# Another order on SyncE and VectorE ahead of the attention products of a macaron block

### Which function is being tuned?

```python
def _L0_attn_ref(x, w_qkv, w_proj, b_proj):
    ...
    qkv = (x @ w_qkv.T).reshape(B, N, 3, C)
    q, k, v = (qkv[:, :, 0], qkv[:, :, 1], qkv[:, :, 2])
    ...
    q = jax.nn.relu(to_heads(q))
    k = jax.nn.relu(to_heads(k))
    v = to_heads(v)
    v_pad = jnp.pad(v, ((0, 0), (0, 0), (0, 1), (0, 0)), constant_values=PAD_VAL)
    vk = jnp.einsum('bhen,bhdn->bhed', v_pad, k)
    out = jnp.einsum('bhed,bhdn->bhen', vk, q)
    out = out[:, :, :-1] / (out[:, :, -1:] + EPS)
    out = out.reshape(B, C, N).transpose(0, 2, 1)
    return out @ w_proj.T + b_proj

def _L0_ffn_ref(x, w_gate_up, w_proj):
    ...
    wq_gu = ternary_quant(w_gate_up)
    gu = jnp.einsum('bsd,hd->bsh', x, wq_gu)
    gate, up = jnp.split(gu, 2, axis=-1)
    h = jax.nn.silu(gate) * up
    hn = rms_norm(h)
    wq_p = ternary_quant(w_proj)
    return jnp.einsum('bsh,dh->bsd', hn, wq_p)
x = L0_attn_x
x = x + 0.5 * _L0_ffn_ref(_layernorm(x, axis=-1), L0_ffn_w_gate_up, L0_ffn_w_proj)
x = x + _L0_attn_ref(_layernorm(x, axis=-1), L0_attn_w_qkv, L0_attn_w_proj, L0_attn_b_proj)
x = x + 0.5 * _L0_ffn_ref(_layernorm(x, axis=-1), L0_ffn_w_gate_up, L0_ffn_w_proj)
return x
```

### Which lines change?

SyncE turns the second pair's input forms (`turn_forms(4, 1)`) ahead of tile 14's hidden products (`turn_h(14)`), where it turned them behind. On VectorE, in quarter 3 of tile 13, the statistics of token tile 3 and tile 13's mean square stand ahead of the low half of the weight forms, the shifts of token tiles 1 and 3 follow in that quarter instead of in quarter 0 of tile 14, and the sums of the second pair's forms move from quarter 2 of tile 14 to quarter 0 of tile 15. The semaphore that counts turned weight forms becomes two, one for even and one for odd pairs; the slots of the pairs are the same as before, written as a table.

```diff
+PAIR_SLOT = (6, 6, 7, 7, 7, 7)
...
+def same_slot_before(n):
+
+    return max(k for k in range(n) if PAIR_SLOT[k] == PAIR_SLOT[n])
...
-            return slot(6 if n < 2 else 7).bitcast(F16)[:, 0:2 * WIDE].rearrange("p (r n) -> p r n", r=2)
+            return slot(PAIR_SLOT[n]).bitcast(F16)[:, 0:2 * WIDE].rearrange("p (r n) -> p r n", r=2)
...
-        pairT_here = sem("pairT_here")
+        pairT_here = [sem(f"pairT_here{i}") for i in range(2)]
...
-                if i > EARLY:
+                if i > EARLY and i < LAYER - 1:
                     turn_h(i - 1)
...
             turn_forms(4, 1)
+            turn_h(LAYER - 2)
...
-                    act.wait_ge(pairT_here, 32 * n)
+                    k = same_slot_before(n)
+                    act.wait_ge(pairT_here[k % 2], 32 * (k // 2 + 1))
...
-                    dve.wait_ge(pairT_here, 64 if i == 14 else 32 * WEIGHT_PAIRS)
+                    for k in range(2):
+                        dve.wait_ge(pairT_here[k], 32 if i == 14 else 96)
...
+                if (i, q) == (13, 3):
+                    ln_stats(4, 3)
+                    mean_squares(13)
                 for n in pairs_cut(i)[q // 2:q // 2 + 1]:
                     if q % 2:
                         pair_low(n)
                     else:
                         pair_sums(n)
-                if (i, q) in ((12, 1), (12, 2), (13, 2), (13, 3)):
-                    ln_stats(4, {(12, 1): 0, (12, 2): 2, (13, 2): 1, (13, 3): 3}[i, q])
-                if (i, q) in ((12, 3), (14, 0)):
+                if (i, q) in ((12, 1), (12, 2), (13, 2)):
+                    ln_stats(4, {(12, 1): 0, (12, 2): 2, (13, 2): 1}[i, q])
+                if (i, q) in ((12, 3), (13, 3)):
                     for t in (0, 2) if i == 12 else (1, 3):
                         turn_shift(4, t)
-                if (i, q) in ((13, 1), (14, 2)):
-                    forms_sums(4, i - 13)
+                if (i, q) in ((13, 1), (15, 0)):
+                    forms_sums(4, (i - 13) // 2)
...
-                mean_squares(i)
+                if i != 13:
+                    mean_squares(i)
```

More of the change, by code:

```diff
@@ L704, in turn_pair @@
                     sp.dma_start_transpose(place.rearrange("p o k m -> p (o k) m"), w_cut(n)[:, r, :])\
-                      .then_inc(pairT_here, 16)
+                      .then_inc(pairT_here[n % 2], 16)
             def load_unit(u):
@@ L2119, in product @@
                     pe.wait_ge(formT_here[s], 32 * (b + 1))
-                    pe.wait_ge(pairT_here, 32 * DC)
+                    for k in range(2):
+                        pe.wait_ge(pairT_here[k], 16 * DC)
                 elif p == 1:
-                    pe.wait_ge(pairT_here, 32 * WEIGHT_PAIRS)
+                    for k in range(2):
+                        pe.wait_ge(pairT_here[k], 16 * WEIGHT_PAIRS)
                 if p in (1, 2, 7):
```

### What did one profiled run look like?

How to read it: one execution, slowest core, us unless ns; L and a number is a source line. 1 busy time by engine, 2 the same in 40 slices (tenths; PEclk the granted TensorE clock), 3 DMA queues, 4 the chain that set the end, 5 groups by cost and what they waited for, 6 DMA issues and landing times. The chain is left out here.

```text
span 865.1 us, 13381 instructions
## 1 busy us (share of the span) xinstructions
PE 843.8 (98%) x4877; PEld 405.3 (47%) x4942; DVE 597.4 (69%) x1120; ACT 479.6 (55%) x902; POOL 74.6 (9%) x123
## 2 busy tenths in 40 slices
PE   6999999999999999899999999999999999999998
PEld 5644444444444444364646464444444444444445
DVE  7999997924597666575787868576667666764451
ACT  7986667536654455564666545355545454544460
POOL 2211001201011010000101011000000000000000
PEclk9999999999999999999999999999999999999999
DMA  9999408995868879771223135432543424343346
GB/s 258 187 171 137 78 1 167 215 226 165 181 198 208 164 156 201 158 132 22 56 32 65 23 102 222 137 71 45 110 88 69 95 62 94 62 95 68 84 81 146
DMA packets 264240, 104.48 MB, mean 121 GB/s; under 512 B 248560, under 2 KB 251376, under 8 KB 262128
## 3 DMA queue, kind: packets, MB, share of 16 engines
q1 hardware_dynamic: 254048, 74.80, 45.1%
q0 software_dynamic: 6176, 21.50, 9.0%
q10 hardware_dynamic: 3952, 7.34, 2.7%
HBM read 33.82 MB, written 12.58 MB: 54 GB/s over the span
## 5 line engine op out<-in xcount | busy, mean ns | idle before, releaser
L2013 PE MATMUL proj_ps<-down_w,slots 128*128 128x512 bf16 x502 | 111.4, 379 | 0.6 <-issue 0.2
L1410 DVE SCALAR_TENSOR_TENSOR slots<-slots,inv 128x512 f16<-128x512 f32 x124 | 90.7, 743 | 5.8 <-ACT slots L974 5.6
L974 ACT ACTIVATE slots<-slots,inv 128x512 f16<-128x512 f32 x124 | 86.0, 711 | 13.5 <-POOL inv L826 8.9
L1397 DVE SCALAR_TENSOR_TENSOR slots<-up_ps,silu 128x512 f32<-128x512 f32 x61 | 42.0, 688 | 64.7 <-ACT silu L953 40.8
L1994 PE MATMUL gate_ps<-gu_w,xT 128*128 128x512 bf16 (+1 forms) x386 | 81.8, 353 | 2.7 <-ACT silu L953 2.3
L1994 PE MATMUL up_ps<-gu_w,xT 128*128 128x512 bf16 (+1 forms) x382 | 81.4, 352 | 1.1 <-DVE slots L1397 0.6
L2013 PEld LDWEIGHTS proj_ps<-down_w,slots 128*128 128x128 f16 x512 | 49.9, 98 | 60.9 <-DVE xs L1419 0.8
L963 ACT ACTIVATE o_buf<-slots 128x512 f32<-128x512 f32 x72 | 45.2, 628 | 51.4 <-DVE slots L1397 50.8
L821 POOL TENSOR_TENSOR few<-few 128x1 f32<-128x1 f32 x48 | 32.4, 674 | 282.4 <-DVE few L1367 274.9
L2013 PE MATMUL gate_ps<-down_w,slots 128*128 128x512 bf16 x250 | 55.9, 379 | 0.3
L1994 PEld LDWEIGHTS gate_ps<-gu_w,xT 128*128 128x128 f16 x392 | 35.9, 98 | 42.8 <-ACT silu L953 3.9
(11 more groups left out here) (277 smaller groups left out, 1562.3 us busy)
## 6 DMA issues: line engine op xcount, KB each, us to landing
gu_kept<-gu_w POOLq DMA_DIRECT2D x4, 1024.0 KB, 4.7
gu_forms_kept<-att_w POOLq DMA_DIRECT2D x4, 1024.0 KB, 6.6
gu_w<-gu_kept POOLq DMA_DIRECT2D x4, 1024.0 KB, 6.3
att_w<-gu_forms_kept POOLq DMA_DIRECT2D x4, 1024.0 KB, 12.1
out_dram<-xs SPq DMA_DIRECT2D x15, 256.0 KB, 2.0
xs<-in_L_attn_x_dram SPq DMA_DIRECT2D x3, 1024.0 KB, 8.9
aw<-in_L_attn_w_qkv_dram ACTq DMA_DIRECT2D x12, 256.0 KB, 2.9
slots<-in_L_ffn_w_gate_up_dram ACTq DMA_DIRECT2D x5, 512.0 KB, 6.9
```

The lines of the kernel that those rows point to most:

```text
L974: nc.scalar.activation(h_halves(i)[:, 0, q * 512:(q + 1) * 512], h_rows(i, q), ACT.Copy, scale=inv[:, i % 8:i % 8 + 1]).then_inc(hi_done, 1)
L1397: nc.vector.scalar_tensor_tensor(out=h_rows(i, q), in0=bank(up_ps, j), scalar=gu_out(i), in1=silu_rows(j), op0=ALU.mult, op1=ALU.mult).the ...
L1410: nc.vector.scalar_tensor_tensor(out=h_halves(i)[:, 1, q * 512:(q + 1) * 512], in0=h_rows(i, q), scalar=inv[:, i % 8:i % 8 + 1], in1=h_hal ...
L2013: mm = nc.tensor.matmul(proj_bank(i), h_turned(i)[:, r, j, :], down_w[:, j, :], start=(r + j == 0), stop=(r == 1 and j == HC - 1))
```

### How fast was the old version?

| what | value |
| --- | --- |
| time, median of 3 runs | 866.1 us (864.06 to 878.07) |
| the profiled execution, its time | 867.0 us |
| its span | 865.1 us |
| TensorE matmul busy | 843.8 us (98%) |
| VectorE busy | 597.4 us (69%) |
| ScalarE busy | 479.6 us (55%) |
| mean granted TensorE clock | 0.996 |
| granted TensorE clock, 360 to 365 us / 365 to 370 us | 0.77 / 0.89 |

### What was predicted before the run?

TensorE, busy for 98% of the span, was taken as the bound. Savings of 3.9 us (forms) and 1.0 us (silu wait), 4.9 us from 866.1, gave 861.2, taken as 862.0 us, range 857.5 to 867.0.

### Faster or slower?

Change in run time: +0.62%.

The changed kernel takes 871.25 us (median of 22 runs), the kernel before 865.97 us (22 runs). The ratio is 1.0062, with a 95% interval of 1.0042 to 1.0081: slower by 0.6%, some 5.4 us, where 862.0 us had been forecast.

The account below looks back on a forecast made before the run.

Parts of the forecast that it names:

- The products of tile 14, now later, are read only after block 0's products, so they have room.: Tile 14's hidden products, turned by SyncE after the second pair's forms: the later turn was counted as costing nothing.
- the second pair's forms can be turned from 353.85, when VectorE has their low half: SyncE's turn of the second pair's forms: could go from 353.85 and, taking 6.23 us, be ready at 360.08.
- the forecast's margin: Ahead of the second pair's products: forms ready at 360.08, TensorE through at 360.21, a thin 0.13 us.
- 3.9 us from the forms (2.16 us of pause and 1.74 us of slow matmuls behind it): TensorE at the second pair's first products: forms turned first remove the gap and the slow matmuls, 3.9 us less.
- 1.0 us, half of TensorE's wait for ScalarE's silu in tile 14: Tile 14: earlier mean square and moved sums let SyncE's and ScalarE's later work come sooner, 1.0 of 2.0 us.
- VectorE's sums in tile 15 have room: VectorE's sums of forms, 1.67 us, leave tile 14 and reappear in tile 15, where it has room.
- The slower side as it was named: Sums delay tile 15's hidden products by 1.67 us and forms land late behind a busy DMA: 867.8 us.

### Why was the prediction wrong?

The forecast was 862.0 us, between 857.5 and 867.0; the changed kernel took 871.25, and was slower than before.

**The main cause.** SyncE works through one queue in order. Tile 14's hidden products, moved behind the second pair's input forms, now stand in that queue while TensorE is already in the attention products, ahead of the loads of the last two output weight units. These loads (of the weights of the attention's output projection) go out at 366.27 and 368.73 instead of 361.78 and 363.74, ScalarE waits 4.33 and 1.19 us for them with an eviction in its queue behind, and TensorE idles for 4.37 us and then runs slow: the stretch from the last products ahead of that pause to the group of 24 matmuls behind it took 13.74 us where the kernel before took 6.51, which is 7.23 us more. With SyncE's order put back and all else of the change kept, the kernel took 865.18 us (ratio to before 1.0004, interval 0.9987 to 1.0021); with SyncE's order alone put into the kernel before, 869.27 us (1.0054, 1.0038 to 1.0070); and with the forms still first but the unit loads ahead of tile 14's products, 864.94 us (1.0007, 0.9986 to 1.0029). Part of the lateness in these times is TensorE's own longer pause in tile 15; what tells the kernels apart is where the first of the two loads stands against the first product of the second pair of forms. In the three kernels with the wait it goes out 4.10 to 4.24 us behind that product, in the three without (before, SyncE's order put back, unit loads ahead) 0.59 to 0.75 us ahead of it.

**The step that failed: "The products of tile 14, now later, are read only after block 0's products, so they have room."** The forecast put the cost of turning these products later at nothing; it measured 7.23 us. The products themselves had room: their project starts at 391.74 with no wait. But what stood behind them in the queue had none. The prediction asked who reads the moved work and not who is queued behind it. Before, the turn of tile 14's products stood from 351.09 to 356.05, of which the forms, ready at 353.85, could have used the last 2.2 us; moved behind the forms it takes 5.29 us of a stretch that has no slack. There was a place with slack: in the changed kernel SyncE is idle until 355.64, while by the kernel's waits the turns of units 12 and 13, with the two loads behind them, could have gone from 348.70, when tile 15's last up products were done (the conversions were done at 348.48). They took some 4.5 us. That order was not run.

**That the second pair's forms can be turned from 353.85, when VectorE has their low half: wrong in its time, right in its effect for another reason.** The turn of the second pair's forms waits for more than VectorE's low half. SyncE's waits in the changed kernel from 345 to 375 us (us in total, times, longest):

```profile
SPq L660 <- PE proj_ps L2026: 6.0, 1, 6.0
SPq L659 <- ACT x_buf L1125: 4.7, 1, 4.7
```

It waits for the project of tile 13, which still reads the buffer that the forms go into; in the changed kernel that project runs from 348.54 to 355.61 and the turn starts at 355.64, 1.8 us later than forecast. With SyncE's order alone the project ends sooner and the turn starts at 353.43. The Trainium skill, page "DMA: Bandwidth & Descriptors", section "Anatomy of one DMA — SWDGE (gpsimd) path", says that DMA engines do not wait on semaphores and that the issuing sequencer does so ahead of the dispatch; the trace agrees for SyncE, as the turn of tile 14's products, issued at 351.09 before, stood behind that wait and the forms' turn until 359.46. Had the function that turns the forms been read for all its waits, the idle time of SyncE would have been seen. The pause of 2.16 us ahead of the second pair's products did go, in the changed kernel and with SyncE's order alone. That was not the forecast's margin: the end of the same project also lets TensorE's attention products begin, so the turn starts some 0.2 us behind them (355.64 against 355.44, and 353.43 against 353.24 with the order alone) and lands while they go through the first pair's forms.

**3.9 us from the forms (2.16 us of pause and 1.74 us of slow matmuls behind it): reached in the profiled execution, too much as a forecast for the median.** Between the two profiled executions this stretch became 3.82 us shorter. But the 1.74 us came from one execution with a mean granted clock of 0.996. Of the 19 executions of before that ran beside the experiments, ten had a mean clock of 1.000, so they can hardly have lost 1.74 us there. With SyncE's order put back, a pause of 1.59 us at the same place left no slow matmuls: six took 1.47 us. What most executions could gain was the pause.

**1.0 us, half of TensorE's wait for ScalarE's silu in tile 14: removed in full, and taken back.** Tile 14 became 2.03 us shorter, more than forecast. But in tile 15 VectorE's first product waits (5.07 us in the changed kernel, 4.60 before) for the weight forms of the last pair to be turned, as it overwrites their buffer. In all six kernels SyncE issues that turn 24.7 to 25.1 us after tile 14's first product, however fast tile 14 is: 308.99 and 333.69 before, 309.46 and 334.20 after. TensorE only comes sooner to the same wait, 2.69 us in place of 0.60, and in the changed kernel's profiled execution the matmuls behind it ran slow (2.89 and 2.63 us for eight where 1.89 is usual). So the stretch in tile 15 gave 3.43 us back. It was forecast that SyncE's and ScalarE's later work in tile 14 would come sooner: ScalarE's silu did (318.18 in place of 320.74), SyncE's turn did not. The mean square, which the forecast named, was not needed: with it alone back at its old place, the silu wait stayed away.

**VectorE's sums in tile 15 have room: right.** The sums of the second pair's forms, moved into tile 15, stand behind the product that waits for the weight forms, so they cannot have made that pause; VectorE's last product of tile 15 starts at 350.19, before at 350.50; and the kernel that keeps them with SyncE's old order shows no loss (865.18 us).

**The slower side as it was named** (867.8 us, from tile 15's hidden products delayed by the sums and forms that land late) did not come: the products were not delayed and the forms were in time. The slower result came by a way that the prediction had not looked at.

### What carries over to other kernels?

Before an entry of an in-order queue is moved back, list what is queued behind its new place and who waits for that, not only who reads the moved entry; here one reordering gained 2.16 us at one reader and cost 7.23 us at another, two queues away. Work that fills an unavoidable wait of a queue is best left there, or replaced by other work that is ready. And ahead of a wait whose end another chain sets (here the last weight transposes), a faster stage gains nothing: it lengthens the wait.

### What did the runs show of the hardware?

A longer pause can cost more than itself: behind 4.37 us of idle time six matmuls took 2.74 us in place of 1.46 and the granted clock over 10 us was 0.66. Shorter pauses did not always do so, and their length alone does not tell which: behind 2.16 us in the kernel before twelve matmuls took 4.66 us in place of 2.92, and behind 2.69 us in the changed kernel eight took 2.89 in place of 1.89; but behind 2.66 us with SyncE's old order, and behind 2.79 us with the mean square back at its place, eight took 1.90. With one execution of each this shows that it varies, not why. ScalarE does not pass over an instruction that waits: the eviction's products were done by 370.05, and it ran at 373.78, right behind the conversions and the spread. The Trainium skill, page "Perfetto Trace Analysis", section "Tensor Engine Instruction (MATMUL, LD_WEIGHTS)", calls ScalarE's queue strictly first in, first out; the trace agrees.
